# The order of VectorE's sums and counts at the change of visits, in a graph layer by seven block products

### Which function is being tuned?

```python
# x: 8192 x 256, float32; adj: 8192 x 8192, int32 zeros and ones; U: 256 x 256
a = adj.astype(float32)
deg = sum(a, axis=0)
agg = einsum('ji,jd->id', a, x) / deg[:, None]
h = relu(einsum('id,kd->ik', agg, U))
out = layernorm(x + h)          # over the last axis, eps 1e-5
```

### What was edited?

In the sums at the change of visits, the read of P7's bank moves from fifth to third place, ahead of the two sums that use ScalarE's copies. The last two sums move from ahead of the subtraction of step 2 to behind it, and the counts of steps 0 to 2 from behind that subtraction to behind that of step 3. Other engines' waits get the new numbers. No instruction is added or removed.

```diff
@@ GpSimd
                     if t == SLOTS - 1:
-                        merge(c - 1, C11, 4)
+                        merge(c - 1, C11, 5)
@@ TensorE, step 0 of a visit (and alike ahead of the last projections)
-                                pe.wait_ge(combined, combines + {P2: 1, P6: 2, P7: 5}[b])
+                                pe.wait_ge(combined, combines + {P2: 1, P6: 2, P7: 3}[b])
@@ VectorE, combine_first
                 nc.vector.tensor_tensor(c_sb[:, C22], acc[P6][:, :], c_sb[:, C12], ALU.add).then_inc(combined, 1)
+                dve.wait_ge(multiplied, products(v, STEPS - 1, P7 + 1))
+                dve.wait_ge(combined, sums + 2)
+                nc.vector.tensor_tensor(c_sb[:, C21], acc[P7][:, :], c_sb[:, C22], ALU.add).then_inc(combined, 1)
                 dve.wait_ge(copied, copies + 3)
                 nc.vector.tensor_tensor(p_copies[:, 1], p_copies[:, 1], p_copies[:, 0],
                                         ALU.add).then_inc(combined, 1)
-                dve.wait_ge(combined, sums + 3)
+                dve.wait_ge(combined, sums + 4)
                 nc.vector.tensor_tensor(c_sb[:, C12], c_sb[:, C22], p_copies[:, 1], ALU.add).then_inc(combined, 1)
-                dve.wait_ge(multiplied, products(v, STEPS - 1, P7 + 1))
-                nc.vector.tensor_tensor(c_sb[:, C21], acc[P7][:, :], c_sb[:, C22], ALU.add).then_inc(combined, 1)
@@ VectorE, visit, after subtract_edges(v, t)
+                    if t == 2 and not after_plain:
+                        combine_second(v - 1)
+                    if t == 3:
+                        for late in range(3):
+                            count_edges(v, c, late)
                     if t >= 3:
                         count_edges(v, c, t)
-                    if t == 1 and not after_plain:
-                        combine_second(v - 1)
-                    if t == 2:
-                        for late in range(3):
-                            count_edges(v, c, late)
@@ VectorE, after the last visit
             combine_first(VISITS - 1)
-            add_last(C11, 4)
+            add_last(C11, 5)
             combine_second(VISITS - 1)
```

More of the change, by code:

```diff
@@ L430, in _ @@
                 if m == P6 or m == P7:
-                    pe.wait_ge(combined, (VISITS - 1) * COMBINES + {P6: 2, P7: 5}[m])
+                    pe.wait_ge(combined, (VISITS - 1) * COMBINES + {P6: 2, P7: 3}[m])
                 if m == BANK7:
```

### What does the profiler show before the change?

One profiled execution on the slowest core, in us unless ns is written; L12 is line 12 of the kernel. 1 busy time (PEld: TensorE's weight loads), 2 busy tenths in 40 slices (PEclk: granted clock), 3 DMA queues, 4 the chain that ended last, 5 costly groups with the idle time before them and its releaser, 6 DMA issues.

```text
span 941.2 us, 14406 instructions
## 1 busy us (share of the span) xinstructions
PE 908.7 (97%) x3988; PEld 738.6 (78%) x3988; DVE 757.9 (81%) x1134; ACT 652.7 (69%) x890; POOL 201.6 (21%) x284
## 2 busy tenths in 40 slices
PE   6999999999999999999999999999999999999994
PEld 5778878888887878787778888878878788787883
DVE  6576788887879797898766788897888988889875
ACT  5786666667566666676777676777867778677774
POOL 3112212131222212121112112122131221312102
PEclk9999999999999999999999999999999999999997
DMA  9999979899897979799989999989989899898922
GB/s 151 147 129 115 98 95 106 87 115 88 114 99 102 103 99 105 123 115 130 159 108 123 121 131 102 141 110 126 148 96 138 110 124 154 93 135 113 129 71 108
DMA packets 100283, 109.67 MB, mean 117 GB/s; under 512 B 6944, under 2 KB 97312, under 8 KB 99104
## 3 DMA queue, kind: packets, MB, share of 16 engines
q0 software_dynamic: 71648, 74.47, 83.3%
q1 hardware_dynamic: 28336, 34.61, 11.6%
q10 hardware_dynamic: 272, 0.26, 0.1%
HBM read 293.86 MB, written 16.78 MB: 330 GB/s over the span
## 4 chain that ended last, share of the span: by engine, by line
PE 77%; DVE 7%; ACT 6%; issue 5%; DMA 3%; SPq 0%; DVEq 0%; ACTq 0%; POOLq 0%; POOL 0%
PE acc L389 62%; PE acc L357 9%; PE acc L334 3%; PE acc L336 3%; DVE s_ring L671 3%; DMA x_raw<-x 2%; ACT p_copies L493 2%; ACT s_ring L485 1%; ACT t_parts L457 1%; DVE p_copies L691 1%; DVE edges L665 1%; DVE c_sb L701 1%; DVE c_sb L696 1%; ACT c_sb L493 1%; DMA edges<-c_first 1%
## 5 line engine op out<-in xcount | busy, mean ns | idle before, releaser
L389 PE MATMUL acc<-s_ring,t_parts 128*128 128x512 f32 x3136 | 742.8, 394 | 4.6 <-DVE s_ring L671 2.5
L389 PEld LDWEIGHTS acc<-s_ring,t_parts 128*128 128x128 f32 x3136 | 586.4, 188 | 137.1 <-DVE s_ring L671 7.6
L671 DVE TENSOR_TENSOR s_ring<-edges 128x1536 fp32r<-128x1536 uint8 x224 | 393.5, 1757 | 109.8 <-PE acc L389 95.4
L478 ACT ACTIVATE s_ring<-edges 128x1024 fp32r<-128x1024 uint8 x224 | 237.1, 1059 | 171.1 <-PE acc L389 120.1
L213 POOL DMA_DIRECT2D edges<-adj x256 | 184.3, 727 | 645.4 <-DVE deg_bytes L680 359.5
L470 ACT ACTIVATE s_ring<-edges 128x1024 fp32r<-128x1024 uint8 x256 | 267.9, 1047 | 5.9 <-PE acc L389 3.6
L357 PE MATMUL acc<-s_ring,t_parts 128*128 128x512 f32 x384 | 102.8, 397 | 11.0 <-ACT s_ring L485 9.1
L680 DVE TENSOR_TENSOR deg_bytes<-deg_bytes,edges 128x512 uint16 (+1 forms) x256 | 107.4, 420 | 1.2
L357 PEld LDWEIGHTS acc<-s_ring,t_parts 128*128 128x128 f32 x384 | 71.8, 190 | 31.3 <-ACT s_ring L485 14.6
L665 DVE TENSOR_TENSOR edges<-edges 128x1024 uint16<-128x1024 uint16 x128 | 87.8, 686 | 3.5 <-DMA edges<-adj 2.6
L517 ACT ACTIVATE x_raw<-rows,neg_mean 128x256 f32<-128x256 f32 x56 | 28.6, 510 | 53.4 <-DVE neg_mean L734 53.4
(11 more groups left out here) (54 smaller groups left out, 317.6 us busy)
## 6 DMA issues: line engine op xcount, KB each, us to landing
edges<-adj POOLq DMA_DIRECT2D x256, 256.0 KB, 8.7
x_raw<-x SPq DMA_DIRECT2D x32, 256.0 KB, 7.3
c_first<-c_sb SPq DMA_DIRECT2D x8, 1024.0 KB, 3.9
x_raw<-x SPq DMA_DIRECT2D x56, 128.0 KB, 6.6
c_sb<-c_first POOLq DMA_DIRECT2D x14, 512.0 KB, 7.0
out<-rows SPq DMA_DIRECT2D x56, 128.0 KB, 5.7
edges<-c_first SPq DMA_DIRECT2D x1, 1024.0 KB, 7.2
out<-edges SPq DMA_DIRECT2D x8, 128.0 KB, 1.7
```

Of the source, the lines that this page charges most:

```text
L389: done = nc.tensor.matmul(acc[b][:, :], t_parts[:, t, part * PRODUCTS + f, :], s_ring[:, ring, s, :], start=(t == 0 and part == 0), stop=( ...
L478: nc.scalar.activation(s_ring[:, ring, S1:A22 + 1, :], edges[:, slot, 2:5:2, :], ACT.Copy).then_inc(converted, 1)
L671: nc.vector.tensor_tensor(s_ring[:, ring, S3:S4 + 1, :], edges[:, slot, 1:4, :], edges[:, slot, 0:3, :], ALU.subtract).then_inc(subtracted, 1)
```

### How fast was the old version?

| what | value |
|---|---|
| median of 3 runs | 940.02 us (939.79 to 943.73) |
| profiled execution, own time / span | 942.86 us / 941.2 us |
| busy: PE / PEld / DVE / ACT / POOL | 908.7 / 738.6 / 757.9 / 652.7 / 201.6 us |
| granted TensorE clock, mean | 0.992 of full speed |
| share of the chain that ended last: PE / DVE / ACT | 77% / 7% / 6% |
| VectorE's subtraction (L671), 224 times | 393.5 us busy, 1757 ns each |
| VectorE's count (L680), 256 times | 107.4 us busy, 420 ns each |
| VectorE idle ahead of the sum of copies (L691), until ScalarE's copy | 6.7 us, 13 times |
| GpSimd waiting to issue a load until a count (L680) | 359.5 us, 105 times, longest 12.2 us |
| VectorE waiting for a load of edges | 2.6 us, 2 times |

### Did it help?

The kernel now needs 1.2% less time.

The kernel after takes 930.51 us (median of 4 runs, 929.64 to 932.43) against 941.88 us for the kernel before (median of 4, 939.79 to 943.79). The ratio is 0.9876, with a 95% interval of 0.986 to 0.9892, so the time fell by 1.24% (11.7 us). Forecast were 930.3 us, in a range of 928.3 to 935.0. The profiled execution took 932.43 us, with a span of 930.7 us.

A forecast was written before the change was run, and what follows sets the result against it. TensorE was taken to set the pace, held up twice by VectorE at each of twelve changes of visits. 0.34 + 0.50 us, 0.84 us per change, make 10.1 us; from 940.0 us the forecast was 930.3 us, range 928.3 to 935.0.

The forecast's parts named there:

- Both stalls: At twelve changes of visits, weight loads wait 0.60 us for P7's bank and 0.63 us for step 2's subtraction; both should go.
- The margin called thin: Displaced work lies ahead of step 4's subtraction, ready near 193.9 where needed at 194.4; no new stall likely.
- The sum of two stalls, 0.34 + 0.50 us: TensorE's loss per change of visits: 0.34 us from 179.71 to 183.22, 0.50 us from there to 188.71, together 0.84 us.
- 10.1 us forecast: Gain over the whole kernel: 0.84 us lost at each of 12 changes of visits, with little coming back.
- The strongest way to the other side: Edge slots free 1.5 us later; without load slack twelve delays cost 18 us, about 948 us net; held unlikely, slower 0.04.

### Why was the prediction right?

**The main cause.** At twelve changes of visits VectorE had more to do than fitted before TensorE's first need of the subtraction of step 2, and TensorE lost 0.97 us at each. The new order puts everything that TensorE does not wait for behind what it does wait for. From the first to the last combination of blocks at a change of visits the kernel took 788.2 us before and 776.6 us after. The 11.6 us less in this stretch are the whole gain: 1.24% of the time by the clock is 11.7 us. TensorE now runs through the change without a gap in its matmuls, and a visit of the first pass takes 50.8 us, the 224 matmuls alone.

**Both stalls go, and no new one comes: right.** The prediction placed the end of step 2's subtraction near 186.8 us, step 3's near 189.9 and step 4's near 193.9; in the profile after they end at 187.02, 190.01 and 194.23. The margin called thin was thinner still: at step 4 the weight loads wait 0.16 us, without stopping the matmuls. The prediction gave step 4 0.5 us of margin, because it let TensorE ask for P7's bank at 183.04, where the bar of the last matmul ends, and counted the later needs from there (183.04 + 4.99 + 2 x 3.17 = 194.4). The weight load had by then been waiting since 182.61 (183.21 less 0.60), as this line of the kernel before shows:

```profile
183.21 4.87 PEld L389 LDWEIGHTS acc<-s_ring,t_parts 128*128 128x128 f32 x22 [0.60 <-DVE c_sb L696]
```

Counted from there, TensorE needs every later subtraction 0.43 us sooner than the prediction said, step 4's near 193.97 instead of 194.4; in the kernel after it asked at 194.12 (194.28 less 0.16), in a trace where the combination starts 0.17 us later (179.51 and not 179.34). That no new stall came was a nearer thing than forecast.

**The sum of two stalls, 0.34 + 0.50 us: sound as a total, but not two separate costs.** The prediction read 0.34 us lost at the bank of P7 and 0.50 us at the subtraction of step 2, and added them. The total was sound, since it is just how late TensorE restarts at step 2, and the change removed both. But they were not two costs that could be saved one by one, which the prediction left open. The restart was set by VectorE's queue up to the end of that subtraction (188.66 us in one change of the trace, TensorE at 188.71), in which VectorE did not wait for TensorE at all. With P7's bank read fourth instead of fifth and nothing else changed, the bank's stall went, yet the kernel gained only 0.16% (ratio 0.9984, 0.9972 to 0.9996), 1.5 us, and not the 4.1 us that twelve times 0.34 would give: TensorE waited at the subtractions of steps 1 and 2 instead. Read third, ahead of the sum that must wait for ScalarE's copy, the same sum gained 5.6 us (5.5 in the stretch), because it fills 0.5 us in which VectorE idled and so shortens the queue. Moving only the last sums and first counts behind the subtractions gained 6.3 us (5.7 in the stretch); then the bank was what remained. Only with both are both limits out of the way. That 5.5 and 5.7 add up to nearly 11.6 is no sign of two independent stalls: the idle time that the third place fills (0.49 us) happens to be as long as what the bank's stall costs alone (0.49 us).

**The size, 10.1 us forecast and 11.6 to 11.7 measured: a term was missed.** The first matmul behind a stall took 499 ns to its end, where the median is 389: 0.11 us more. The row of the kernel before has shortest, median and longest duration:

```profile
L389 PE MATMUL acc<-s_ring,t_parts x231: 388/389/499, 178.8 to 231.9; 128*128 128x512 f32 x116
```

The starts agree: the matmul behind that first one starts 0.34 us after it, and 0.23 us is the usual distance. The prediction had this inside its 0.50 us for the first stall, but it stopped counting at the restart after the second. 0.84 + 0.11 is 0.95 us, beside 0.97 measured from visit to visit.

**That 930.3 us lie so near 930.5 is in part luck.** The forecast started from 940.0 us, the median of the three runs known then; with a fourth run the kernel before has 941.88 us. A start 1.9 us too low and a gain 1.7 us too small (9.7 us, from 940.0 to 930.3, against 11.4 between the medians) cancelled each other. On 941.88 us the forecast gain would have given 932.2 us.

**The counts may move without starving the loads: right.** The strongest way to the other side was a time near 948 us if edge slots that come free 1.5 us later delay the loads. The first loads of a visit were issued 11.53 us behind the start of the combination, where it was 10.35 us before, so 1.2 us later, and a load took 10.5 us to land instead of 8.7 (medians). VectorE still waited for a load only twice, 3.0 us in all against 2.6. A visit takes no longer than its matmuls, so the loads had the slack.

**The move of the counts, which the prediction gave no price of its own,** is needed too. With the counts put back ahead of step 3's subtraction, and all else as in the kernel after, it took 934.48 us, 7.8 us less than the kernel before. Its trace shows 3.0 us more than the kernel after in the same stretch, as a stall at step 3.

### What carries over to other kernels?

When the limiting engine stalls several times in a row on one helper engine, the last restart measures the loss of all, as it did here. Removing an earlier stall inside it moves the wait and saves little (0.16% here); what shortens the helper's queue up to the last need, or moves other work behind it, can. So put the helper's work in the order in which the limiting engine asks for it, fill the helper's own waits with work that is ready, and then look one or two steps further for the place where the postponed work is paid. Measure a repeated stall from period to period and not from the idle time listed.

### What was not expected of the hardware?

**Two sums of equal size on VectorE follow each other sooner when the second does not wait for the first.** Starts lie 0.61 us apart for sums without a wait between them (duration 0.68 to 0.69 us, so the next starts 0.08 us before the recorded end). They lie 0.73 us apart where the second waits for the first's semaphore and reads its result. The wait alone is enough: of the last two sums the second waits for the first too, but reads nothing that the first wrote, and starts 0.72 us behind it (kernel before):

```profile
184.74 0.69 DVE L701 TENSOR_TENSOR c_sb<-c_sb,p_copies 128x512 f32<-128x512 f32 x1
185.46 0.69 DVE L704 TENSOR_TENSOR c_sb<-c_sb,p_copies 128x512 f32<-128x512 f32 x1
```

The Trainium skill, "Perfetto Trace Analysis", section "Per-engine timelines", tells that the next instruction may begin to fetch before the recorded end, while the semaphore is given only at that end. The trace agrees with it, by the 0.61 and 0.73 us.

**The listed idle time understates a stall.** Over the span the matmuls' rows give 2.1 us of waiting for P7's bank and 2.5 us for the subtraction, 4.6 us, where 11.6 us came back. Each matmul is listed with 0.39 us but they start 0.227 us apart, so that the first 0.16 us of a gap lie under the last one's bar, and the 0.11 us of the slower first matmul lie in a bar too. For 24 stalls the two make 6.5 us, and 4.6 + 6.5 is 11.1 us.

**The start of a run differs by itself.** The first combination came at 127.6 us in the profile before, at 125.9 in the one with P7's bank read fourth and at 128.1 in the one with it read third, and these three run the same program up to there. In the kernel after, where some counts ahead of that point moved too, it came at 128.7. TensorE's granted clock in the first 60 us was 0.97, 1.00, 1.00 and 0.91 of full speed; below 1.00 it is a mean of time at its two levels, 1.2 and 2.4 GHz, after a start from an engine that had done nothing. In the windows from 60 to 560 us before and after it is 1.00. The lower clock does not account for the later starts, since at 1.00 the combination came both earliest of all and at 128.1; their cause stays open. The spans of the profiles before and after differ by 10.5 us (941.2 and 930.7), where the stretch behind the start differs by 11.6. The rows for the window from 0 to 60 us, of the kernel before and of the kernel after (busy of PE, PEld, DVE, ACT and POOL, granted clock, DMA share, GB/s):

```profile
0.00:60.00 60.00, 48.71 (x200) 38.77 (x201) 38.28 (x68) 39.24 (x50) 14.10 (x25) 0.97 1.07 149
```

```profile
0.00:60.00 60.00, 49.86 (x195) 39.33 (x196) 37.26 (x67) 38.12 (x48) 14.10 (x25) 0.91 1.07 148
```
